# Feed-forward of an adaLN block: turning the normalised rows by DMA transposes of 16-bit halves instead of TensorE products with the identity

## The chip, the cores and the metric

The kernel runs on one core of a Trainium2 chip. The metric is the device time of one execution in microseconds; the time before is 1782.2 us, the median of three runs (1780.37 to 1782.49). The profile comes from one further execution of 1780.5 us, whose span from the first to the last instruction is 1778.9 us. Engines are named as in the profile: PE multiplies matrices, DVE, ACT and POOL work on rows of numbers, SP issues DMAs.

## The reference, cut to what matters

```python
x = L0_attn_x                                     # (2, 4096, 512) float32
h = _layernorm(x) * (1 + ca) + sa
x = x + ga * attention(h)                         # gated linear attention, not touched by the change
h = _layernorm(x) * (1 + cb) + sb
x = x + gb * ffn(h)

def ffn(x):
    x_prev = concatenate([zeros, x[:, :-1, :]], axis=1)       # the row before, in the same sequence
    xr = mu_r * x + (1 - mu_r) * x_prev
    xk = mu_k * x + (1 - mu_k) * x_prev
    r = sigmoid(xr @ W_r.T)
    k = square(relu(xk @ W_k.T))
    return r * (k @ W_v.T)
```

All is float32. The layer norm takes mean and variance over the 512 columns of a row.

## The kernel before, in words

The 8192 rows are cut into 32 blocks of 256 rows, a block into two chunks of 128 rows (one row to a partition). The attention goes through all 32 blocks first and stores x into a scratch tensor in the chip's memory; the feed-forward goes through them again, m = 0 to 31, and is the part that the change touches. In the code a block of the feed-forward has the number n = 32 + m where the layer norm counts both passes (`NB` is 32).

Every engine has its own stream of instructions, written out by hand in the order in which it runs, and waits on semaphores. There is no scheduler: the functions named `ffn_body(m)`, one per engine, are the order. The first two blocks of the feed-forward are mixed with the end of the attention (`crossing`), and `ffn_body(m)` runs for m = 1 to 31.

One block of the feed-forward goes like this, with the lines of the kernel before as the profile gives them. SP loads the rows into `xs` (L110), one of four buffers. DVE takes their statistics (L117, L125, L128), POOL the reciprocal root (L133), and DVE writes the normalised rows to `xn` (L139), rows on partitions. PE turns them, so that columns lie on partitions: eight products of a 128 by 128 piece with the identity (`turn_xn`, L1349) into two banks of PSUM. ACT scales and shifts the result by the modulation (`h2_affine`, L480, four instructions, PSUM to SBUF) into `h2`. From here everything is columns on partitions. DVE forms the difference to the row before (`dd`, L991), `xk` and `xr` from it (L1000, four instructions each), and splits them, with ACT, into a high part of reduced precision and the rest (ACT L569 writes the high part, DVE L1013 the low part), since each product is made as high*high + high*low + low*high. PE multiplies: `fk` (48 products of 256 columns), `fr` and `fv` (24 products of 512 columns each), all at L1341. Between `fk` and `fv`, ACT takes relu and square (L574, L580) and the high part `ka_hi` (L587), DVE the low part `ka_lo` (L1025). ACT takes the sigmoid of `fr` (L592), POOL multiplies it by the gate (`gate_b`, L394), DVE by the result of `fv` (L1031), POOL adds the rows of `xs` to it (`add3`, L401), SP stores (L300).

The work is pipelined by one block and more: while PE multiplies for block m, PE turns and the other engines prepare the rows of block m+1, and DVE normalises those of block m+2. `xn`, `h2`, `dd`, `xk` and `xr` have one buffer each.

A way of turning rows without PE exists in the attention already: POOL copies a chunk of `og` into `og_halves` (L407), all the lower 16-bit halves of the numbers first and then all the upper ones; SP starts a DMA transpose of the 128 by 1024 halves (L343); ACT joins the halves to 32-bit numbers again (L513).

Of the kernel before, what the change touches and what calls it, by code (L numbers as in the profile page):

```python
# [28 lines left out]
U16 = mybir.dt.uint16  # L29
# [116 lines left out]


def closing(n):
    return n % BPB == BPB - 1
# [26 lines left out]
def blocks(nc, at, sem, wait, env):  # L176
# [11 lines left out]
    with ExitStack() as ctx:  # L188
# [58 lines left out]
             for name, kb in (("k", 30), ("r", 46), ("v", 62))}  # L247
# [7 lines left out]
        ka = [at(f"ka_{part}", [P, KT, TB], 190 + 4 * i, F32R) for i, part in enumerate(("hi", "lo"))]  # L255
        xr = [at(f"xr_{part}", [P, KT, TB], 198 + 4 * i, F32R) for i, part in enumerate(("hi", "lo"))]
        KK, RR, FV, TT = (bank[4], bank[5]), (bank[2], bank[3]), (lbank[1], lbank[0]), (bank[0], bank[1])

        mm = {n: sem(ctx, f"mm_{n}") for n in ("t1", "q", "k", "v", "g1", "gate", "lvl", "kt", "o", "ds", "t2", "wo",
                                               "fk", "fr", "fv")}  # L260
        h_full, q_sig, k_f, v_sb, g1_hi, gate_sb, kt_sb, ogt_hi, merged_act, qf_sb = (
            sem(ctx, n) for n in ("h_full", "q_sig", "k_f", "v_sb", "g1_hi", "gate_sb", "kt_sb", "ogt_hi", "merged_act", "qf_sb"))
# [28 lines left out]
        with nc.Block() as block:  # L291
            @block.sync
            def _(sp):
# [43 lines left out]
                mod_load(GB)  # L337

                def turn_og(n, ch):

                    sp.wait_ge(og_halved, 2 * n + ch + 1)
                    wait(sp, mm["wo"], 2 * (n - 1) + ch + 1)
                    sp.dma_start_transpose(halvesT[:, ch, :, :], halves[:, ch, :]).then_inc(og_turned[ch], 16)  # L343

                for n in range(2 * NB - 1):
# [4 lines left out]
                    if n + 2 < 2 * NB:  # L350
                        wait(sp, x_out[n % 2], 16 * (n // 2))
                        sp.wait_ge(ln["stat"], n + 1)
                        ln_load(sp, ln, xf if n + 2 < NB else x2d, n + 2)
                    if n == 0:
                        sp.wait_ge(wo_centred, 1)
                        sp.dma_start(wod.rearrange("(k p) n -> p k n", p=P), w_raw["o"][:, :, :]).then_inc(wo_saved, 16)
# [27 lines left out]
            def _(pool):  # L384
# [33 lines left out]
                def crossing():  # L418
# [6 lines left out]
                    for ch in range(NC):  # L425
                        add3(0, ch)

                def ffn_body(m):
                    if m + 2 < NB:
                        ln_rstd(pool, ln, mhalf, NB + m + 2)  # L430
                    for ch in range(NC):
                        gate_b(m, ch)
                    for ch in range(NC):
                        add3(m, ch)
# [29 lines left out]
            def _(act):  # L464
                def h_affine(n):

                    act.wait_ge(h_lo, n) if n > 0 else None
                    for k in range(KT):
                        if k % 2 == 0:
                            act.wait_ge(mm["t1"], 2 * n + k // 2 + 1)  # L470
                        src = bank[5 - 5 * (k // 2)][:, (k % 2) * TB:(k % 2 + 1) * TB]
                        act.activation(hF[:, k, :], src, ACT.Identity, scale=scl[0][:, n // BPB, k:k + 1],  # L472
                                       bias=sft[0][:, n // BPB, k:k + 1]).then_inc(h_full, 1)

                def h2_affine(m, banks):
                    act.wait_ge(halo, m + 1)
                    for k in range(KT):
                        if k % 2 == 0:
                            act.wait_ge(mm["t1"], 2 * (NB + m) + k // 2 + 1)
                        last = act.activation(h2[:, k, 1:TB + 1], banks[k // 2][:, (k % 2) * TB:(k % 2 + 1) * TB], ACT.Identity,  # L480
                                              scale=scl[1][:, m // BPB, k:k + 1], bias=sft[1][:, m // BPB, k:k + 1])
                    last.then_inc(h_sb, 1)
# [202 lines left out]

                def ffn_body(m):
                    if m > 1:
                        for pair in range(2):
                            relu_of(m, pair)
                            square(m, pair)  # L690
                        for pair in range(2):
                            ka_high(m, pair)
                    if m + 1 < NB:
                        h2_affine(m + 1, TT)
                    for ch in range(NC):
                        r_sigmoid(m, ch)
# [51 lines left out]
            def _(dve):  # L748
# [284 lines left out]
                def apply_next(n):  # L1033
                    dve.wait_ge(mm["t1"], 2 * n)
                    ln_apply(dve, ln, n)
# [189 lines left out]
                def ffn_body(m):  # L1225
                    n = NB + m
                    if m > 1:
                        for pair in range(2):
                            ka_low(m, pair)
                        if m + 2 < NB:  # L1230
                            ln_stats(dve, ln, n + 2)
                    if m + 1 < NB:
                        shift(m + 1, "k")
                        shift(m + 1, "r")
                        if m > 1 and m + 2 < NB:
                            ln_var(dve, ln, n + 2)
                        low(m + 1, "k")
                        low(m + 1, "r")
                    if m == 1:
                        ln_stats(dve, ln, n + 2)  # L1240
                        ln_var(dve, ln, n + 2)
                    if m + 2 < NB:
                        apply_next(n + 2)
# [92 lines left out]
            def _(pe):  # L1336
# [292 lines left out]
                def ffn_body(m):  # L1629
                    if m > 1:  # L1630
                        pe.wait_ge(xk_lo, m + 1)
                        for d in range(KT):
                            if d % 2 == 0:
                                pe.wait_ge(relu, 2 * (m - 1) + d // 2 + 1)
                            fk_rows(m, d)
                    if m + 1 < NB:
                        pe.wait_ge(h_sb, m + 1)
# [112 lines left out]
```

## Time and profile before

| | |
|---|---|
| median of the runs shown | 1782.2 us |
| the profiled execution, its span | 1780.5 us, 1778.9 us |
| PE busy (share of the span) | 1760.4 us (99%) |
| DVE busy | 1521.7 us (86%) |
| ACT busy | 829.3 us (47%) |
| POOL busy | 364.1 us (20%) |
| chain that ended last, by engine | PE 94%, DVE 5% |

The first part of the page gives the busy time of each engine; the chain is the work followed back from the last instruction, at each step to what released it. A share over the whole span mixes the attention and the feed-forward, so the stretch of the feed-forward has to be looked at by itself.

### The profile page before, as it was taken

Reading aid. Unit: us, or ns where it says so; the run is one execution under the profiler, and the core shown is the slowest. Engines: PE = TensorE matmul, PEld = TensorE weight load, DVE = VectorE, ACT = ScalarE, POOL = GpSimd, SP = SyncE. Lnnn points to the kernel's source line nnn. Section 1 sums busy time; section 2 is a strip of 40 time slices with the busy share of each in tenths; the row PEclk is TensorE's granted clock in tenths of the full one; section 3 lists DMA queues with packets and bytes.
Section 4 is the critical chain, followed back from the end, with each engine's and each line's share of the span. In section 5 each row is a group of like instructions: output and inputs, shape, how many; then the busy total and the mean of one; then the engine's idle time right before and its main releaser. Section 6 shows DMA issues by size and latency. Waiting matters only on the chain.

```text
span 1778.9 us, 45434 instructions
## 1 busy us (share of the span) xinstructions
PE 1760.4 (99%) x18909; PEld 1583.8 (89%) x18909; DVE 1521.7 (86%) x3483; ACT 829.3 (47%) x1493; POOL 364.1 (20%) x303
## 2 busy tenths in 40 slices
PE   9999999999999999999999999998999999999999
PEld 7888989989999899989999899977889898989888
DVE  7898989989899899989898889998777778787875
ACT  4444444444444544444444544444454545445453
POOL 1000111101110111101110111102434343434443
PEclk9999999999999999999999999999999999999999
DMA  6122113211221112311121112211221211111110
GB/s 237 49 61 60 38 37 80 54 37 38 43 66 38 37 39 58 98 38 37 43 67 37 38 38 55 55 49 47 73 72 48 72 52 68 60 60 60 60 60 36
DMA packets 107700, 102.02 MB, mean 57 GB/s; under 512 B 65748, under 2 KB 67560, under 8 KB 107496
## 3 DMA queue, kind: packets, MB, share of 16 engines
q1 hardware_dynamic: 107480, 99.11, 19.6%
q8 instruction: 150, 2.46, 0.6%
q14 instruction: 54, 0.44, 0.1%
q10 hardware_dynamic: 16, 0.00, 0.0%
HBM read 48.77 MB, written 34.60 MB: 47 GB/s over the span
## 4 chain that ended last, share of the span: by engine, by line
PE 94%; DVE 5%; issue 1%; ACT 0%; DVEq 0%; ACTq 0%
PE bank L1341 64%; PE lvl L1341 9%; PE bank L1448 3%; PE bank L1349 3%; PE bank L1455 3%; PE bank L1447 3%; PE lvl L1416 3%; PE bank L1439 1%; PE lvl L1399 1%; PE lvl L1434 1%; PE lvl L1428 1%; PE bank L1674 0%; PE bank L1667 0%; DVE xk L1000 0%; DVE K L931 0%
## 5 line engine op out<-in xcount | busy, mean ns | idle before, releaser
L133 POOL TENSOR_TENSOR ln_rs<-ln_ve,mhalf 128x2 f32<-128x2 f32 x64 | 82.8, 1293 | 865.5 <-DVE ln_ve L128 865.5
L1341 PE MATMUL bank<-hT_hi,wq_hi 128*128 128x256 f32 x512 | 148.2, 289 | 1.4 <-DVE hT_lo L759 1.2
L407 POOL COPY og_halves<-og 128x1024 uint16<-128x1024 uint16 x60 | 65.6, 1093 | 407.5 <-DVE og L956 407.5
L1341 PE MATMUL bank<-hT_hi,wk_hi 128*128 128x256 f32 x512 | 148.2, 289 | 0.0
L1341 PE MATMUL bank<-xk_hi,fk_hi 128*128 128x256 f32 x512 | 145.1, 283 | 0.6 <-DVE xk_lo L1013 0.6
L1341 PE MATMUL bank<-hT_hi,wq_lo 128*128 128x256 f32 x512 | 144.9, 283 | 0.0
L1341 PE MATMUL bank<-hT_lo,wk_hi 128*128 128x256 f32 x512 | 144.9, 283 | 0.0
L1341 PE MATMUL bank<-xk_hi,fk_lo 128*128 128x256 f32 x512 | 144.9, 283 | 0.0
L1341 PE MATMUL bank<-xk_lo,fk_hi 128*128 128x256 f32 x512 | 144.9, 283 | 0.0
L1341 PE MATMUL bank<-hT_lo,wq_hi 128*128 128x256 f32 x512 | 144.8, 283 | 0.0
L1341 PE MATMUL bank<-hT_hi,wk_lo 128*128 128x256 f32 x512 | 144.7, 283 | 0.0
L1025 DVE TENSOR_TENSOR ka_lo<-rl,ka_hi 128x512 fp32r<-128x512 f32 x64 | 41.4, 687 | 112.3 <-ACT ka_hi L587 112.3
L574 ACT ACTIVATE rl<-bank 128x512 f32<-128x512 f32 x64 | 38.2, 597 | 194.3 <-PE bank L1341 194.3
L139 DVE TENSOR_SCALAR xn<-xs,ln_mv,ln_rs 128x512 f32<-128x512 f32 x128 | 124.8, 1016 | 1.7 <-POOL ln_rs L133 1.7
L486 ACT ACTIVATE QX<-bank 128x512 f32<-128x512 f32 x64 | 38.3, 599 | 188.3 <-PE bank L1341 188.3
L472 ACT ACTIVATE hF<-bank,sft,scl 128x256 f32<-128x256 f32 x128 | 61.8, 564 | 100.5 <-PE bank L1349 99.5
L1341 PE MATMUL bank<-wo_hi,ogT_hi 128*128 128x512 f32 x256 | 106.3, 415 | 0.6 <-DVE ogT_lo L803 0.4
L1341 PE MATMUL bank<-fr_hi,xr_hi 128*128 128x512 f32 x256 | 103.2, 403 | 3.5 <-DVE xr_lo L1013 3.5
L1341 PE MATMUL bank<-wv_hi,hT_hi 128*128 128x512 f32 x256 | 104.3, 408 | 0.0
L394 POOL TENSOR_TENSOR r<-r,gab 128x512 f32<-128x512 f32 x64 | 101.2, 1601 | 11.7 <-ACT r L592 11.7
L1341 PEld LDWEIGHTS bank<-hT_hi,wq_hi 128*128 128x128 f32 x512 | 98.0, 191 | 4.5 <-DVE hT_lo L759 1.4
L1341 PE MATMUL bank<-wo_lo,ogT_hi 128*128 128x512 f32 x256 | 100.7, 393 | 0.0
(234 smaller groups left out, 5754.0 us busy)
## 6 DMA issues: line engine op xcount, KB each, us to landing
xs<-in_L_attn_x SPq DMA_DIRECT2D x32, 512.0 KB, 3.9
x_scratch<-xs SPq DMA_DIRECT2D x32, 512.0 KB, 3.4
xs<-x_scratch SPq DMA_DIRECT2D x32, 512.0 KB, 3.6
out<-xs SPq DMA_DIRECT2D x31, 512.0 KB, 2.8
mod_raw<-in_L_wmod SPq DMA_DIRECT2D x6, 1024.0 KB, 7.3
raw_q<-in_L_attn_wq SPq DMA_DIRECT2D x2, 512.0 KB, 4.9
raw_k<-in_L_attn_wk SPq DMA_DIRECT2D x1, 1024.0 KB, 5.8
raw_v<-in_L_attn_wv SPq DMA_DIRECT2D x1, 1024.0 KB, 6.7
```

Of the source, the lines that this page charges most:

```text
L133: pool.tensor_tensor(out=ln["rs"][:, :], in0=ln["ve"][:, :], in1=mhalf[:, :], op=ALU.pow).then_inc(ln["rstd"], 1)
L139: last = dve.tensor_scalar(ln["xn"][:, ch, :], chunk(ln, n, ch), ln["mv"][:, ch, 0:1], ln["rs"][:, ch:ch + 1], ALU.subtract, ALU.mult)
L394: pool.tensor_tensor(out=r[:, ch, :], in0=r[:, ch, :], in1=gab[:, m // BPB + B, :], op=ALU.mult).then_inc(r_gb, 1)
L407: pool.tensor_copy(halves[:, ch, :].rearrange("p (two e) -> p two e", two=2), og[n % 2][:, ch, :].bitcast(U16).rearrange("p (e two) -> p t ...
L472: act.activation(hF[:, k, :], src, ACT.Identity, scale=scl[0][:, n // BPB, k:k + 1], bias=sft[0][:, n // BPB, k:k + 1]).then_inc(h_full, 1)
L1025: dve.tensor_tensor(out=ka[1][:, 2 * pair:2 * pair + 2, :], in0=rl[:, 2 * pair:2 * pair + 2, :], in1=ka[0][:, 2 * pair:2 * pair + 2, :].bi ...
L1341: last = pe.matmul(dst, lhs(a, s), rhs(b, s), start=(t == 0), stop=(t == len(terms) - 1))
L1349: last = pe.transpose(banks[k // 2][:, col:col + P], xn[:, ch, k * P:(k + 1) * P], ident[:, :])
L1416: last = pe.matmul(dst[quad, :, g, :], K[par][:, g, quad], rhs, start=True, stop=True)
L1447: pe.matmul(bank[2][:, h * P:(h + 1) * P], Qf[:, g, :], S[ch][:, h, :], start=True, stop=False)
L1448: last = pe.matmul(bank[2][:, h * P:(h + 1) * P], A[:, g, :], V[par][:, ch, h * P:(h + 1) * P], start=not from_state, stop=True)
L1455: last = pe.matmul(bank[3 + ch][:, h * P:(h + 1) * P], Kt[:, ch, h, :], V[par][:, ch, h * P:(h + 1) * P], start=True, stop=True)
```

## The change

For the feed-forward's blocks 3 to 31 (`by_dma(n)` is n >= 35) the eight products of `turn_xn` are no longer issued. In their place POOL copies each of the two chunks of `xn` into 16-bit halves (`f_split`), SP starts one DMA transpose for each chunk (`turn_f`), and ACT joins the halves (`f_join`) and then scales and shifts from SBUF (`h2_scaled`, four instructions, which take the place of `h2_affine`).

The orders of DVE, ACT and POOL in `ffn_body` are changed with it. On SP the two transposes of block m+1 stand between the load of block m+2 and the store of block m-1.

```diff
+def by_dma(n):
+    return n >= NB + 3
+
+def dma_before(n):
+    return sum(by_dma(j) for j in range(n))
+
+def pe_before(n):
+    return n - dma_before(n)
...
+        f_halves = at("f_halves", [P, NC, 2 * E], 174, U16)
+        f_halvesT = at("f_halves_turned", [P, NC, 2 * KT, P], 160, U16)
+        xnT = at("xn_turned", [P, NC, KT, P], 170)
...
+                def turn_f(n, ch):
+                    sp.wait_ge(xn_halved, NC * dma_before(n) + ch + 1)
+                    wait(sp, xn_joined, NC * (dma_before(n) - 1) + ch + 1)
+                    sp.dma_start_transpose(f_halvesT[:, ch, :, :], f_halves[:, ch, :]).then_inc(xn_turned[ch], 16)
...
+                    if NB + 2 < n + 1 < 2 * NB:
+                        for ch in range(NC):
+                            turn_f(n + 1, ch)
...
+                def f_split(n, ch):
+                    pool.wait_ge(ln["xn_ready"], n + 1)
+                    wait(pool, xn_turned[ch], 16 * dma_before(n))
+                    pool.tensor_copy(f_halves[:, ch, :].rearrange("p (two e) -> p two e", two=2),
+                                     xn[:, ch, :].bitcast(U16).rearrange("p (e two) -> p two e", two=2)).then_inc(xn_halved, 1)
+
                 def ffn_body(m):                         # POOL
                     if m + 2 < NB:
                         ln_rstd(pool, ln, mhalf, NB + m + 2)
+                    if 1 < m < NB - 2:
+                        for ch in range(NC):
+                            f_split(NB + m + 2, ch)
                     for ch in range(NC):
                         gate_b(m, ch)
+                    if m == 1:
+                        for ch in range(NC):
+                            f_split(NB + m + 2, ch)
...
+                def f_join(m, ch):
+                    n = NB + m
+                    act.wait_ge(xn_turned[ch], 16 * (dma_before(n) + 1))
+                    act.wait_ge(h_sb, m)
+                    act.copy(xnT[:, ch, :, :].rearrange("p k t -> p (k t)").bitcast(U16).rearrange("p (e two) -> p two e", two=2),
+                             f_halvesT[:, ch, :, :].rearrange("p (two k) t -> p two (k t)", two=2)).then_inc(xn_joined, 1)
+
+                def h2_scaled(m):
+                    for ch in range(NC):
+                        f_join(m, ch)
+                    act.wait_ge(halo, m + 1)
+                    act.wait_ge(xn_joined, NC * (dma_before(NB + m) + 1))
+                    for k in range(KT):
+                        last = act.activation(h2[:, k, 1:TB + 1].rearrange("p (c t) -> p c t", c=NC), xnT[:, :, k, :], ACT.Identity,
                                               scale=scl[1][:, m // BPB, k:k + 1], bias=sft[1][:, m // BPB, k:k + 1])
                     last.then_inc(h_sb, 1)
...
                 def ffn_body(m):                         # ACT
+                    if 2 < m < LAST:
+                        h2_scaled(m + 1)
...
-                    if m + 1 < NB:
+                    if m == 1:
                         h2_affine(m + 1, TT)
+                    if m == 2:
+                        h2_scaled(m + 1)
...
                 def apply_next(n):
-                    dve.wait_ge(mm["t1"], 2 * n)
+                    dve.wait_ge(mm["t1"], 2 * pe_before(n))
+                    wait(dve, xn_halved, NC * dma_before(n))
...
                 def ffn_body(m):                         # DVE
                     n = NB + m
+                    early = 2 < m < LAST
+                    if m > 1 and m + 2 < NB:
+                        ln_stats(dve, ln, n + 2)
+                        ln_var(dve, ln, n + 2)
+                    if early:
+                        shift(m + 1, "k")
+                        if m + 2 < NB:
+                            apply_next(n + 2)
                     if m > 1:
                         for pair in range(2):
                             ka_low(m, pair)
-                        if m + 2 < NB:
-                            ln_stats(dve, ln, n + 2)
+                    if m == 2:
+                        apply_next(n + 2)
                     if m + 1 < NB:
-                        shift(m + 1, "k")
+                        if not early:
+                            shift(m + 1, "k")
                         shift(m + 1, "r")
-                        if m > 1 and m + 2 < NB:
-                            ln_var(dve, ln, n + 2)
                         low(m + 1, "k")
                         low(m + 1, "r")
                     if m == 1:
                         ln_stats(dve, ln, n + 2)
                         ln_var(dve, ln, n + 2)
-                    if m + 2 < NB:
                         apply_next(n + 2)
...
-                    if m + 1 < NB:                       # PE
+                    if m == 1:
                         pe.wait_ge(h_sb, m + 1)
                         turn_xn(NB + m + 1, TT)
```

On DVE one block stood so before, from the low part `ka_lo` of block m to the product with `fv` (L1031); the names are those of the section on the kernel, `rl` is the squared relu, `vec` holds the factors mu.

```order
L1025 TENSOR_TENSOR ka_lo<-rl,ka_hi 128x512 x2
L117 BN_STATS ln_st<-xs 128x6 x2
L991 TENSOR_TENSOR dd<-h_144 128x1024
L1000 SCALAR_TENSOR_TENSOR xk_148<-dd,vec,h_144 128x256 x4
L1000 SCALAR_TENSOR_TENSOR xr_150<-dd,vec,h_144 128x256 x4
L1008 COPY h_144<-h_144 128x4
L125 BN_AGGR ln_mv<-ln_st 128x2 x2
L128 TENSOR_SCALAR ln_ve<-ln_mv 128x2
L1013 TENSOR_TENSOR xk_lo<-xk_148,xk_hi 128x1024
L1013 TENSOR_TENSOR xr_lo<-xr_150,xr_hi 128x1024
L139 TENSOR_SCALAR xn<-xs,ln_mv,ln_rs 128x512 x2
L1031 TENSOR_TENSOR r<-lvl,r 128x512 x2
```

And so in the changed kernel, for the blocks m = 3 to 29 (every line number behind the diff's first place is some 70 higher; L1053, L1062, L1075, L1087 and L1093 are the L991, L1000, L1013, L1025 and L1031 of before):

```order
L117 BN_STATS ln_st<-xs 128x6 x2
L125 BN_AGGR ln_mv<-ln_st 128x2 x2
L128 TENSOR_SCALAR ln_ve<-ln_mv 128x2
L1053 TENSOR_TENSOR dd<-h_144 128x1024
L1062 SCALAR_TENSOR_TENSOR xk_148<-dd,vec,h_144 128x256 x4
L139 TENSOR_SCALAR xn<-xs,ln_mv,ln_rs 128x512 x2
L1087 TENSOR_TENSOR ka_lo<-rl,ka_hi 128x512 x2
L1062 SCALAR_TENSOR_TENSOR xr_150<-dd,vec,h_144 128x256 x4
L1070 COPY h_144<-h_144 128x4
L1075 TENSOR_TENSOR xk_lo<-xk_148,xk_hi 128x1024
L1075 TENSOR_TENSOR xr_lo<-xr_150,xr_hi 128x1024
L1093 TENSOR_TENSOR r<-lvl,r 128x512 x2
```

The statistics, `dd`, `xk` and the normalising (L139) have moved ahead of `ka_lo`; `xr` stays behind it, and the normalising no longer stands at the block's end.

On ACT, from the high part `ka_hi` of block 2 to the sigmoids of block 3, before:

```order
L587 CAST ka_hi<-rl 128x512 x2
L480 ACTIVATE h_144<-bank,sft_56,scl_54 128x256 x4
L592 ACTIVATE r<-bank 128x512 x2
L569 CAST xk_hi<-xk_148 128x1024
L569 CAST xr_hi<-xr_150 128x1024
L574 ACTIVATE rl<-bank 128x512
L580 ACTIVATE rl<-rl 128x512
```

The same place in the changed kernel (L645, L650, L627, L632 and L638 are the L587, L592, L569, L574 and L580 of before; L529 is `f_join`, L538 the scaling from SBUF):

```order
L645 CAST ka_hi<-rl 128x512 x2
L529 COPY xn_turned<-f_halves_turned 128x2x512 x2
L538 ACTIVATE h_144<-xn_turned,sft_56,scl_54 128x256 x4
L650 ACTIVATE r<-bank 128x512 x2
L627 CAST xk_hi<-xk_148 128x1024
L627 CAST xr_hi<-xr_150 128x1024
L529 COPY xn_turned<-f_halves_turned 128x2x512 x2
L538 ACTIVATE h_144<-xn_turned,sft_56,scl_54 128x256 x4
L632 ACTIVATE rl<-bank 128x512
L638 ACTIVATE rl<-rl 128x512
```

In block 2 the joins and the scaling stand behind `ka_hi`, where the scaling stood; from block 3 on they stand ahead of the relu of the block, right behind `xr_hi`. With that block 2 of the changed kernel has them twice, once for block 3 and, at its end, for block 4.

## Rows read from the trace of the kernel before

**Rows 1.** Windows: stretch, its length, busy (count) PE, PEld, DVE, ACT, POOL, clock, DMA.

```profile
1268.00:1768.00 500.00, 499.80 (x2972) 445.77 (x2971) 385.88 (x643) 242.40 (x399) 207.60 (x143) 1.00 0.17 59
```

**Rows 2.** Chain of waits in order, one block: start, length, what.

```profile
1512.95 5.75 PE bank L1341 x48
1518.70 0.87 PE bank L1349 x8
1519.58 5.47 PE bank L1341 x24
1525.04 5.44 PE lvl L1341 x24
```

**Rows 3.** Timeline of PE, and L1349 by line: start, length, instruction, count.

```profile
1518.42 0.28 PE L1341 MATMUL bank<-xk_hi,fk_lo 128*128 128x256 f32 x1
...
1519.33 0.47 PE L1341 MATMUL bank<-fr_hi,xr_hi 128*128 128x512 f32 x1
...
L1349 PE MATMUL bank<-ident,xn x232: 272/273/273, 1255.5 to 1747.2; 128*128 128x128 f32 x116
```

**Rows 4.** Timeline of DVE in one block; idle time in brackets.

```profile
1503.01 1.29 DVE L1025 TENSOR_TENSOR ka_lo<-rl,ka_hi 128x512 fp32r<-128x512 f32 x2 [3.72 <-ACT ka_hi L587]
...
1505.41 1.21 DVE L991 TENSOR_TENSOR dd<-h 128x1024 f32<-128x1024 f32 x1
1506.66 1.68 DVE L1000 SCALAR_TENSOR_TENSOR xk<-dd,vec,h 128x256 f32<-128x256 f32 x4
1508.24 1.67 DVE L1000 SCALAR_TENSOR_TENSOR xr<-dd,vec,h 128x256 f32<-128x256 f32 x4
...
1512.66 2.96 DVE L139 TENSOR_SCALAR xn<-xs,ln_mv,ln_rs 128x512 f32<-128x512 f32 x2
```

**Rows 5.** Timeline of POOL in the same block.

```profile
1512.14 3.20 POOL L394 TENSOR_TENSOR r<-r,gab 128x512 f32<-128x512 f32 x2
1516.30 2.54 POOL L401 TENSOR_TENSOR xs<-xs,r 128x512 f32<-128x512 f32 x2 [0.96 <-DVE r L1031]
```

**Rows 6.** Timeline of ACT in the same block.

```profile
1503.40 1.92 ACT L480 ACTIVATE h<-bank,sft,scl 128x256 f32<-128x256 f32 x4
...
1509.95 1.06 ACT L569 CAST xr_hi<-xr 128x1024 fp32r<-128x1024 f32 x1 [0.53 <-DVE xr L1000]
```

**Rows 7.** Timelines of POOL and DVE at two places, and DVE alone.

```profile
708.23 1.16 POOL L407 COPY og_halves<-og 128x1024 uint16<-128x1024 uint16 x1 [6.40 <-DVE og L956]
...
708.39 1.25 DVE L866 TENSOR_TENSOR Tot<-Tot 128x128 f32<-128x128 f32 x1
709.55 0.38 DVE L867 TENSOR_TENSOR TS<-Tot 128x128 f32<-128x128 f32 x1
...
1751.36 1.84 POOL L394 TENSOR_TENSOR r<-r,gab 128x512 f32<-128x512 f32 x1 [4.59 <-ACT r L592]
...
1752.08 3.62 DVE L1000 SCALAR_TENSOR_TENSOR xk<-dd,vec,h 128x256 f32<-128x256 f32 x4
...
517.08 0.99 DVE L139 TENSOR_SCALAR xn<-xs,ln_mv,ln_rs 128x512 f32<-128x512 f32 x2
```

**Rows 8.** Split, transpose and join by line, times in ns.

```profile
L407 POOL COPY og_halves<-og x60: 1036/1086/1157, 76.2 to 1146.4; 128x1024 uint16<-128x1024 uint16 x60
...
DMA to landing us min/median/max: 3.0/3.1/5.0
...
L513 ACT COPY og<-og_halves_turned x60: 1345/1362/1382, 80.4 to 1152.6; 128x1024 uint16<-128x1024 uint16 x60
```

**Rows 9.** Timelines and chain around the second block: ACT, DVE, chain of PE.

```profile
1256.91 1.13 ACT L587 CAST ka_hi<-rl 128x512 fp32r<-128x512 f32 x2
...
1259.95 1.21 DVE L991 TENSOR_TENSOR dd<-h 128x1024 f32<-128x1024 f32 x1
...
1264.92 1.22 DVE L1013 TENSOR_TENSOR xk_lo<-xk,xk_hi 128x1024 fp32r<-128x1024 f32 x1
...
1267.48 5.75 PE bank L1341 x48
```

More of the change, by code:

```diff
@@ L260, in blocks @@
                                                "fk", "fr", "fv")}
+        xn_halved, xn_joined = (sem(ctx, n) for n in ("xn_halved", "xn_joined"))
+        xn_turned = [sem(ctx, f"xn_turned{n}") for n in range(NC)]
         h_full, q_sig, k_f, v_sb, g1_hi, gate_sb, kt_sb, ogt_hi, merged_act, qf_sb = (
@@ L469, in h_affine @@
                         if k % 2 == 0:
-                            act.wait_ge(mm["t1"], 2 * n + k // 2 + 1)
+                            act.wait_ge(mm["t1"], 2 * pe_before(n) + k // 2 + 1)
                         src = bank[5 - 5 * (k // 2)][:, (k % 2) * TB:(k % 2 + 1) * TB]
@@ L478, in h2_affine @@
                         if k % 2 == 0:
-                            act.wait_ge(mm["t1"], 2 * (NB + m) + k // 2 + 1)
+                            act.wait_ge(mm["t1"], 2 * pe_before(NB + m) + k // 2 + 1)
                         last = act.activation(h2[:, k, 1:TB + 1], banks[k // 2][:, (k % 2) * TB:(k % 2 + 1) * TB], ACT.Identity,
+                                              scale=scl[1][:, m // BPB, k:k + 1], bias=sft[1][:, m // BPB, k:k + 1])
+                    last.then_inc(h_sb, 1)
+                def f_join(m, ch):
[11 more added lines that the diff above has]
+                        last = act.activation(h2[:, k, 1:TB + 1].rearrange("p (c t) -> p c t", c=NC), xnT[:, :, k, :], ACT.Identity,
                                               scale=scl[1][:, m // BPB, k:k + 1], bias=sft[1][:, m // BPB, k:k + 1])
```

## The prediction

> **What bounds the kernel now.** I read the page first: PE is busy 99% of the span, so the question is whether PE's time in the stretch concerned is work or waiting. The windows answer that for 500 us in the middle of the feed-forward: PE 499.8 us busy at a granted clock of 1.00, DVE 385.9, ACT 242.4, POOL 207.6 [rows 1]. The chain of waits then shows what one block is made of: 5.75 us of `fk`, 0.87 of the turning, 5.47 of `fr`, 5.44 of `fv`, with no other engine between them [rows 2]. That is 17.53 us a block, all of it PE. DVE comes second with 385.88/500 of it, 13.5 us, and stands idle 3.72 us a block, ahead of `ka_lo` [rows 4]. So time taken from PE is gained as long as nothing else needs more than what is left, and DVE has the smallest reserve.
>
> **What is removed.** 232 products at L1349 [rows 3], eight in each of 29 blocks. The chain gives eight of them 0.87 us [rows 2]; from the timeline, `fr` starts 0.91 us after the last product of `fk` [rows 3], where 5.75/48 = 0.12 is the usual step, so 0.79. The first `fr` product also shows 0.47 us where the chain's step is 5.47/24 = 0.23, so I take the chain's figure: 29 x 0.87 = 25.2 us, with 29 x 0.79 = 22.9 as the lower end. A block would then need 17.53 - 0.87 = 16.66 us of PE.
>
> **What is added, engine by engine.** The attention makes the same three steps with the same shapes [rows 8]: a split on POOL takes 1.04 us undisturbed, a transpose lands 3.1 us after its issue (5.0 at most), a join on ACT takes 1.36. For two chunks POOL gets 2.1 us more a block and ACT 2.7. ACT's 242.4/500 of a block is 8.5, so it comes to 11.2 of 16.66; POOL comes from 7.3 to 9.4. Neither is full. The scaling reads SBUF now; no row shows that form, and between nothing gained and half a microsecond lost I keep the 1.92 us for four [rows 6]. On SP, what is queued behind the transposes is the store of block m-1, and that waits for `add3`, which POOL does after the splits in question anyhow; nothing is delayed. On ACT, what stands behind a join that waits is the relu of the block, and through it `ka_lo` and `fv`. DVE's new wait (the old rows must have been split before `xn` is overwritten) was met a block earlier.
>
> **POOL and DVE disturb each other.** This is where the change can cost. A DVE sum of 128x128 that began during a POOL split took 1.25 us, the like one behind it 0.38; POOL's split ran from 708.23 to 709.39, and DVE ended 0.25 later [rows 7]. The four `xk` instructions took 3.62 us in the one block in which both `gate_b` fell on them [rows 7], instead of 1.68 [rows 4]: 1.94 lost to two POOL instructions. The normalising takes 2.96 us in the feed-forward, where `gate_b` runs at the same time [rows 4, 5], and 0.99 alone [rows 7]. So while a POOL instruction runs, a DVE instruction of these kinds stands still until POOL's ends, and POOL's can stand likewise (one `gate_b` there took 1.84 us, where an `add3` takes 1.27). The rows show standing still, not slowing down.
>
> The Trainium skill has a rule to this (page "SBUF — State Buffer", section "Who interferes with whom"): a DVE instruction with two inputs in SBUF and a GpSimd instruction that reads SBUF share a port pair that one of them holds for its whole length, and the other "fully blocks". By that rule, with which the trace agrees, something speaks against this change, which gives POOL two more such instructions and lays them and both `gate_b` beside `ka_lo` and `xr`, which have two inputs in SBUF. Without it, the sum below would keep only the 2.3 us of the start, 1757.6 us in the profiled execution; with it, it comes to 1761.4.
>
> **The ring of the new order.** The orders in which DVE, ACT and POOL now stand make one closed chain for each block: `xr_hi`, two joins, the scaling, `dd`, `xk`, the normalising, then `ka_lo` and `xr` interlocked with the two splits and the two `gate_b`, and again `xr_hi`. With every piece in full and no overlap:
> 1.06 (`xr_hi`) + 2 x 1.36 + 1.92 [rows 6, 8] + 1.21 + 1.68 (`dd`, `xk`) [rows 4] + 0.99 (normalising alone) [rows 7] + 1.29 (`ka_lo`) + 2 x 1.04 (splits) + 1.67 (`xr`) + 2 x 1.27 (`gate_b`, at the length of an undisturbed `add3`, 2.54 for two [rows 5]) = 17.16 us.
> From that goes what overlaps. A DVE instruction released by POOL ended 0.25 us later, instead of taking 0.38: 0.13 saved, four times a block, 0.5. Consecutive DVE instructions start 0.1 us before the one ahead has ended (`xk` starts at 1506.66 with 1.68, `xr` at 1508.24 [rows 4]): about 0.2 in all. To it come five hand-overs between engines at some 0.05 (`xr` ends at 1509.91, `xr_hi` starts at 1509.95 [rows 4, 6]): 0.25. That leaves 16.7 us, against PE's 16.66: the two are level. The ring passes 27 times, so 27 x 0.04 = 1.1 us; its ends are 0 (a ring under 16.66) and, without the overlaps, 27 x 0.50 = 13.5.
>
> **The start of it.** In block 2 the joins come only after `ka_hi`, which ends at 1256.91 + 1.13 = 1258.04 [rows 9]. Two joins and the scaling are done at 1262.68, and `dd`, which started at 1259.95, starts 2.73 later. `xk_lo` ended at 1264.92 + 1.22 = 1266.14, and PE now wants it at 1267.48 - 0.87 = 1266.61: 0.47 of reserve, so PE stands for 2.3 us. The sigmoids of block 2 come late by as much, and `gate_b` with them, right on `xk` (1.94 by rows 7), and a split on `dd` (up to 1.04). Lower end 2.3, upper 5.2; I take 5.0, since both POOL pairs have the time to fall there. As the ring has hardly a reserve, PE doesn't get this back, nor does it need to: it is paid once.
>
> **The sum.** 1780.5 (the profiled execution) - 25.2 + 5.0 + 1.1 = 1761.4 us. The median of the runs stood 1.7 above that execution, so 1763 is what I predict for the runs.
>
> **Rivals.**
> *The ring is the bound at its full length, 17.16 us.* For: the DVE idle time in front of `ka_lo` says little now, since DVE's waiting sits inside its instructions. Against: the overlaps are seen in rows. 1780.5 - 25.2 + 5.0 + 13.5 = 1773.8, in runs 1775.5.
> *PE alone bounds, and the start costs only what the joins cost.* For: ACT and POOL have 5 and 7 us to spare. Against: it needs splits and `gate_b` to miss `xk` and `dd`. 1780.5 - 25.2 + 2.3 = 1757.6, in runs 1759; without any loss 1757.
> *Slower: POOL holds up DVE once more in every block.* The place is `add3` of the block before, which takes 2.54 us right ahead of `dd`; if its second half falls on `dd`, the full ring is 17.16 + 1.27 = 18.43, and 27 x 1.77 = 47.8 us are lost: 1780.5 - 25.2 + 5.0 + 47.8 = 1808, in runs 1810. It decides against the change from a ring of 16.66 + (25.2 - 5.0)/27 = 17.41 on, 0.7 above mine. Against it: between the last sum of a block and `dd` stand the statistics, which give `add3` time.
> *Late transposes.* Behind the second split the ring still has `xr`, two `gate_b`, `xr_hi` and a join to do, 1.67 + 2.54 + 1.06 + 1.36 = 6.6 us, before the second join needs its data; a transpose that lands in 3.1 or 5.0 us is hidden. Only from 6.6 on does each microsecond cost 27.
>
> **Chances.** My forecast 0.58, with a range of its own of 1759.5 to 1768; the full ring 0.14; PE alone 0.13; slower by `add3` 0.09; late transposes 0.03; something that takes back all but nothing 0.03. About 0.2%, 3.6 us, is what a measurement of this kernel can tell from no change. Faster by more: 0.58 + 0.13 + 0.13 of the full ring's 0.14 = 0.84. Slower by more: 0.08 of the 0.09 and the 0.03 of the transposes, 0.11. Within: the remaining 0.05. The range of 1756 to 1779 leaves out the slower cases and a little below PE alone.
>
> **What would show it.** In the profile after: steps of 16.7 us from one `fk` to the next; `fr` starting 0.12 us behind the last product of `fk`; one gap of some 5 us on PE ahead of `fk` of block 3; the normalising at about 1 us for two; `ka_lo` and `xr` drawn out by some 4 us a block, with splits and `gate_b` on top of them; transposes landing in 3 to 5 us. I am wrong if steps are 17.2 or more, with PE waiting for `xk_lo` in every block, or if the join waits for its DMA.

## The result, and the profile after

The changed kernel takes 1760.45 us (median of four runs, 1760.39 to 1762.67), against 1781.31 before (median of four, 1780.37 to 1782.49). The ratio is 0.9888, with a 95% interval of 0.9874 to 0.9902: 20.9 us less. The profiled execution took 1760.39 us, 20.1 less than that of before, with a span of 1758.6.

The chain of waits of the changed kernel in the middle of the feed-forward (start, length, what), to be held against [rows 2]:

```profile
1505.47 11.22 PE bank L1410 x72
1516.69 5.44 PE lvl L1410 x24
1522.13 11.22 PE bank L1410 x72
```

`fk` and `fr` are one piece now, 11.22 = 5.75 + 5.47 us, and with `fv` a block takes 16.66 us, where it was 17.53. PE does nothing but these products. The windows show the same for 450 us, in the columns of [rows 1]: PE is busy all the time, at a granted clock of 1.00. The first row is the start, the 30 us around `fk` of block 3: PE busy 25.71 of 30, so it stood for 4.3 us.

```profile
1260.00:1290.00 30.00, 25.71 (x135) 22.38 (x135) 26.15 (x40) 20.73 (x30) 16.64 (x13) 0.94 0.35 94
1290.00:1740.00 450.00, 450.00 (x2596) 398.89 (x2595) 387.02 (x614) 296.41 (x428) 234.81 (x188) 1.00 0.34 92
```

DVE over one block and a little more (idle time in brackets), to be held against [rows 4]:

```profile
1491.12 1.22 DVE L1053 TENSOR_TENSOR dd<-h 128x1024 f32<-128x1024 f32 x1
1492.38 1.68 DVE L1062 SCALAR_TENSOR_TENSOR xk<-dd,vec,h 128x256 f32<-128x256 f32 x4
1493.97 1.00 DVE L139 TENSOR_SCALAR xn<-xs,ln_mv,ln_rs 128x512 f32<-128x512 f32 x2
1496.41 1.79 DVE L1087 TENSOR_TENSOR ka_lo<-rl,ka_hi 128x512 fp32r<-128x512 f32 x2 [1.44 <-ACT ka_hi L645]
1498.12 2.70 DVE L1062 SCALAR_TENSOR_TENSOR xr<-dd,vec,h 128x256 f32<-128x256 f32 x4
1500.85 1.22 DVE L1070 COPY h<-h 128x4 f32<-128x4 f32 x1
1501.98 1.21 DVE L1075 TENSOR_TENSOR xk_lo<-xk,xk_hi 128x1024 fp32r<-128x1024 f32 x1
...
1505.51 0.69 DVE L1093 TENSOR_TENSOR r<-lvl,r 128x512 f32<-128x512 f32 x1 [0.58 <-PE lvl L1410]
```

The normalising (L139) takes 1.00 us instead of 2.96, since `gate_b` no longer runs beside it. In exchange `ka_lo` takes 1.79 instead of 1.29, `xr` 2.70 instead of 1.67, and the copy of the last column for the next block (L1070, four numbers a partition) 1.22 instead of 0.17. DVE waits 1.44 us for `ka_hi` and 0.58 for `fv`: both times for PE, the one through ACT. POOL in the same stretch shows what drew the three out, the splits (L459) beside `ka_lo`, one `gate_b` (L421) beside `xr`, the other beside the copy:

```profile
1495.03 2.02 POOL L459 COPY f_halves<-xn 128x1024 uint16<-128x1024 uint16 x2 [2.13 <-DVE xn L139]
1498.03 1.32 POOL L421 TENSOR_TENSOR r<-r,gab 128x512 f32<-128x512 f32 x1 [0.97 <-ACT r L650]
1500.74 1.30 POOL L421 TENSOR_TENSOR r<-r,gab 128x512 f32<-128x512 f32 x1 [1.39 <-ACT r L650]
1505.01 2.56 POOL L428 TENSOR_TENSOR xs<-xs,r 128x512 f32<-128x512 f32 x2 [2.97 <-DVE r L1093]
```

ACT, with the joins (L529) and the scaling from SBUF (L538), which takes 2.08 us where it took 1.92 from PSUM [rows 6]:

```profile
1502.45 2.57 ACT L529 COPY xn_turned<-f_halves_turned 128x1024 uint16<-128x1024 uint16 x2
1505.12 2.08 ACT L538 ACTIVATE h<-xn_turned,sft,scl 128x256 f32<-128x256 f32 x4
```

The transposes, by tile (a group is followed by its shortest, median and longest instruction in ns): the joins waited for them once, 0.2 us.

```profile
L529 ACT COPY xn_turned<-f_halves_turned x58: 1333/1351/1367, 1258.0 to 1720.3; 128x1024 uint16<-128x1024 uint16 x58
...
  DMA f_halves_turned<-f_halves: 0.2, 1
...
DMA to landing us min/median/max: 3.1/3.2/4.8
```

And the start. DVE in block 2 of the changed kernel, to be held against [rows 9]: `dd` started at 1262.77, 2.82 us later than before, `xk` took 3.62 instead of 1.68, and PE waited for `xk_lo` (last row, from the list of waits in the feed-forward: who waited for whom, us, times, longest).

```profile
1262.77 1.22 DVE L1053 TENSOR_TENSOR dd<-h 128x1024 f32<-128x1024 f32 x1 [2.31 <-ACT h L538]
1264.03 3.62 DVE L1062 SCALAR_TENSOR_TENSOR xk<-dd,vec,h 128x256 f32<-128x256 f32 x4
...
1269.34 1.22 DVE L1075 TENSOR_TENSOR xk_lo<-xk,xk_hi 128x1024 fp32r<-128x1024 f32 x1
```

```profile
PE bank L1410 <- DVE xk_lo L1075: 4.3, 1, 4.3
```

The wait is not all that the start costs. In the 7.8 us behind it the granted clock of PE was 0.80, a mean between its two levels of 1.2 and 2.4 GHz (columns of [rows 1]), and `fk` of block 3 took 7.21 us from its first product to the first of `fr`, instead of 5.75. That is 1.5 us more, some 5.8 us in all.

```profile
1270.60:1278.40 7.80, 7.79 (x51) 7.70 (x52) 7.68 (x15) 5.84 (x9) 4.27 (x3) 0.80 0.19 69
```

### The profile page after: what moved, and what is told of

Same layout as the page of the kernel before. It is cut to its first block, busy times and chain, and to the rows that moved or that the text cites. A ratio compares the mean times of both kernels' runs of the same rounds, so it can differ in the third digit from the quotient of the medians.

```text
span 1758.6 us, 45285 instructions
## 1 busy us (share of the span) xinstructions
PE 1736.2 (99%) x18677; PEld 1559.8 (89%) x18677; DVE 1544.2 (88%) x3483; ACT 905.6 (51%) x1551; POOL 409.2 (23%) x361
## 4 chain that ended last, share of the span: by engine, by line
PE 94%; DVE 5%; issue 1%; ACT 0%; DMA 0%; POOL 0%; SPq 0%; DVEq 0%; ACTq 0%
PE bank L1410 65%; PE lvl L1410 9%; PE bank L1517 3%; PE bank L1524 3%; PE bank L1516 3%; PE lvl L1485 3%; PE bank L1418 2%; PE bank L1508 1%; PE lvl L1468 1%; PE lvl L1503 1%; PE lvl L1497 1%; PE bank L1743 0%; DVE xn L139 0%; PE bank L1736 0%; DVE xk L1062 0%
## 5 line engine op out<-in xcount | busy, mean ns | idle before, releaser
L1410 PEld LDWEIGHTS bank<-xk_hi,fk_hi 128*128 128x128 f32 x512 | 98.8, 193 | 6.8 <-DVE xk_lo L1075 5.6
L421 POOL TENSOR_TENSOR r<-r,gab 128x512 f32<-128x512 f32 x64 | 85.8, 1342 | 80.5 <-ACT r L650 80.5
L1410 PE MATMUL bank<-fr_lo,xr_hi 128*128 128x512 f32 x256 | 100.7, 393 | 0.0
L428 POOL TENSOR_TENSOR xs<-xs,r 128x512 f32<-128x512 f32 x62 | 79.7, 1300 | 88.8 <-DVE r L1093 88.7
```

The lines of the kernel that those rows point to most:

```text
L421: pool.tensor_tensor(out=r[:, ch, :], in0=r[:, ch, :], in1=gab[:, m // BPB + B, :], op=ALU.mult).then_inc(r_gb, 1)
L428: pool.tensor_tensor(out=dst, in0=dst, in1=r[:, ch, :], op=ALU.add).then_inc(x3, 1)
L1410: last = pe.matmul(dst, lhs(a, s), rhs(b, s), start=(t == 0), stop=(t == len(terms) - 1))
```

## The experiments

All are edits of the changed kernel; the runs of before beside them had medians of 1780.55 to 1780.61 us.

**e1, the old orders with DMA transposes.** `h2_scaled(m + 1)` stands behind `ka_hi` in every block, `f_split` behind `gate_b`, and DVE's `ffn_body` is that of before.

```diff
                 def ffn_body(m):                         # ACT
-                    if 2 < m < LAST:
-                        h2_scaled(m + 1)
...
-                    if m == 2:
+                    if 1 < m < LAST:
                         h2_scaled(m + 1)
```

> The DMA transposes stay, but DVE, ACT and POOL keep the orders of the kernel before (joins and scaling behind ka_hi, splits behind gate_b). Theory A, the moved orders are needed, because the joins make h2 late: in the trace before, dd started at 1505.41 and h2 was ready at 1505.32; two joins of 1.29 put h2 2.6 us later, xk_lo would end at some 1514.1 instead of 1511.6, and fk wants it at 1512.79 - 0.87 = 1511.92, so 2.2 us of waiting in each of 28 blocks, and up to 1.9 more where both gate_b fall on xk: 1760 + 28 x 2.2 to 4.1 = 1822 to 1875 us, slower than before. Rival B, the products taken from PE are the whole of it and the orders hardly matter: 1755 to 1765 us.

1870.9 us, ratio 1.0506 (1.0485 to 1.0527): 90 us slower than before. PE waits for `xk_lo` in every block, and from one `fk` to the next it is 20.62 us; the timeline of PE in e1 has these two starts:

```profile
1493.40 0.58 PE L1399 MATMUL bank<-xk_hi,fk_hi 128*128 128x256 f32 x1 [2.35 <-DVE xk_lo L1070]
...
1514.02 0.39 PE L1399 MATMUL bank<-xk_hi,fk_hi 128*128 128x256 f32 x1 [2.29 <-DVE xk_lo L1070]
```

Theory A holds in its first part: the wait is 2.3 us a block, 2.2 were expected. Taking the products from PE is worth nothing without the new places of the joins, `dd` and `xk`. But the far end of its range was reached in another way than it said: `xk` takes 1.67 us in the blocks looked at, so `gate_b` does not fall on it. What came on top is PE's clock. Behind the waits `fk` took 7.2 to 7.4 us in 13 of the 17 blocks between 1300 and 1640 us, and 5.85 in the other four; the first row is one of the 13, with a granted clock of 0.79, the second is the mean of 450 us (windows of e1):

```profile
1493.40:1501.20 7.80, 7.80 (x51) 7.71 (x52) 5.12 (x5) 1.57 (x3) 7.45 (x7) 0.79 0.20 38
1290.00:1740.00 450.00, 395.82 (x2110) 346.60 (x2109) 304.60 (x506) 244.73 (x352) 203.07 (x154) 0.94 0.29 78
```

**e2, the new orders without DMA transposes.** `by_dma` is never true; PE turns block m+1 ahead of `fk` of block m, from block 3 on.

```diff
 def by_dma(n):
-    return n >= NB + 3
+    return n < 0
...
                 def ffn_body(m):                         # PE
+                    if 2 < m < LAST:
+                        pe.wait_ge(h_sb, m + 1)
+                        turn_xn(NB + m + 1, TT)
                     if m > 1:
                         pe.wait_ge(xk_lo, m + 1)
```

> The new orders of DVE and ACT (scaling, dd, xk and normalising early in the block), but PE turns the rows as before, from block 3 on ahead of fk instead of behind it; no splits, no DMA transposes, no joins. Theory A, PE's own work sets the time of every block: 5.75 + 0.87 + 5.47 + 5.44 = 17.53 us a block as before, so 1780 to 1785 us. Rival C, part of the gain comes from the orders themselves (the normalising takes 1.0 us instead of 2.96): 1765 to 1775 us.

1780.4 us, ratio 0.9999 (0.9990 to 1.0009): no difference from before. The 2 us that DVE saves on the normalising are worth nothing as long as PE has the same to do. With e1 this says that each half of the change alone gains nothing or loses, and both together gain 21 us.

**e7, the removed products put back idle.** Eight products that nothing reads and nothing waits for.

```diff
+                    if 1 < m < LAST:
+                        for k in range(2 * KT):
+                            pe.transpose(TT[k // 4][:, k % 4 * P:(k % 4 + 1) * P], ident[:, :], ident[:, :])
                     pe.wait_ge(xr_lo, m + 1)
```

> The changed kernel with eight products of the identity with itself, into the two banks that are free now, between fk and fr of blocks 2 to 30 (29 times); nothing reads them and nothing waits for them. It gives the price of the removed products alone. Theory A, PE bounds every block: 29 x 0.87 = 25.2 us by the chain of waits, 29 x 0.79 = 22.9 by the starts in the timeline, less up to 0.9 where PE waits anyhow in block 2: 1782.5 to 1785.7 us. Rival E, the ring of DVE, ACT and POOL is the bound or level with PE, and some of the added PE time is hidden in it: under 1780 us.

1786.27 us, ratio 1.0030 (1.0019 to 1.0041). The two ratios differ by 0.0142 of 1781 us, 25.3 us; the medians by 25.8. That is 0.87 to 0.89 us a block, the chain's figure and not the 0.79 between the starts, and the chain of e7 has the old 17.53 us from one `fk` to the next:

```profile
1502.27 5.75 PE bank L1410 x48
1508.02 0.87 PE bank L1710 x8
...
1519.80 5.75 PE bank L1410 x48
```

PE bounds, and the added time is hidden in one block only: ahead of `fk` of block 3 PE waits 3.4 us instead of 4.3. e7 does PE's work of before with the new start, and its median is 5.7 us above that of before: 3.4 of wait and 1.5 of a slower `fk` (7.3 us) are 4.9 of it.

**e4, a shorter `fv`, so that the ring shows.**

```diff
-                            fv_rows(ch)
+                            fv_rows(ch, ((0, 0), (1, 0)) if 2 < m < LAST - 1 else ((0, 0), (0, 1), (1, 0)))
```

> In blocks 3 to 29 the product fv leaves out its terms of the high part of ka with the low part of the weights: 8 of 24 products, 8 x 0.227 = 1.82 us of PE a block, so PE alone would need 14.84 instead of 16.66. All other engines do the same as in the changed kernel. What the step from one fk to the next becomes is the length of whatever stands behind PE. Theory A, the ring has the reserve that DVE's idle time shows (1.44 us ahead of ka_lo and 0.58 ahead of the last sum): step 14.84 to 15.2, 1760.4 - 27 x 1.8 to 1.5 = 1711 to 1721 us. Rival E, the ring is 16.66 to 16.7 us long, level with PE, as the prediction had it: step 16.6, 1758 to 1761 us.

1743.19 us, ratio 0.9788 (0.9774 to 0.9803): 17.3 us less than the changed kernel, where A expected 39 to 49 and E next to nothing. Neither was right. The chain of e4 no longer runs through PE:

```profile
1500.31 1.24 DVE dd L1053
1501.57 0.61 DVE xk L1062 x2
...
1502.37 0.88 DVE xk L1062 x2
1503.25 0.91 DVE xn L139 x2
1504.16 1.20 DVE ka_lo L1087 x2
1505.36 5.23 DVE xr L1062 x4
1510.72 0.85 issue
1511.57 2.60 ACT xn_turned L529 x2
...
1514.77 1.58 ACT h L538 x3
1516.37 1.24 DVE dd L1053
```

From `dd` at 1500.31 to `dd` at 1516.37 it is 16.06 us. That is the ring of the prediction, and here it bounds, as every piece starts where the one before it ends; the issue of 0.85 is `xr_hi`. In the changed kernel it has 16.66 - 16.06 = 0.60 us of reserve, not the 2.0 that DVE stands idle. The reason is in `xr`: 5.23 us in this chain, 2.70 in the changed kernel. As the ring comes earlier against PE, most of the two splits and both `gate_b` fall on `xr`, and DVE's idle time turns into standing still.

A second path ends level with this one, and neither theory had it: DVE's own order. Between 1300 and 1690 us DVE of e4 is busy 385.34 of 390 us and waits for no engine. In the block shown its last instruction ahead of `dd` (L128, 0.55 us beside the end of `add3` and 0.17 without it) ends at 1516.31, and ACT's scaling at 1516.34 (timelines of DVE and ACT in e4):

```profile
1515.76 0.55 DVE L128 TENSOR_SCALAR ln_ve<-ln_mv 128x2 f32<-128x2 f32 x1
...
1514.26 2.08 ACT L538 ACTIVATE h<-xn_turned,sft,scl 128x256 f32<-128x256 f32 x4
```

So 16.06 us is the length of both. By these rows, shortening one of them alone would gain next to nothing; that was not tried.

**e5, each split twice.**

```diff
+                    pool.tensor_copy(halves[:, ch, :].rearrange("p (two e) -> p two e", two=2),
+                                     xn[:, ch, :].bitcast(U16).rearrange("p (e two) -> p two e", two=2))
                     pool.tensor_copy(f_halves[:, ch, :].rearrange("p (two e) -> p two e", two=2),
```

> Each split is made twice, the first time into a scratch tile: two more POOL copies a block, 2.0 us more on POOL, beside ka_lo and xr. Theory A, the reserve of some 2 us in the ring takes them: 1760 to 1765 us, with ka_lo and xr drawn out further. Rival E, no reserve: each POOL instruction in the ring lengthens it by its 1.04 us, 28 x 2.07 = 58 us: some 1818 us.

1784.18 us, ratio 1.0018 (1.0008 to 1.0027): 23.7 us more than the changed kernel, between the two. `dd` starts at 1506.70 and at 1524.16 in its chain, a ring of 17.46 us:

```profile
1506.70 1.14 DVE dd L1055
...
1511.65 4.72 DVE xr L1064 x4
1516.39 1.15 DVE h L1072
...
1524.16 1.14 DVE dd L1055
```

The rows left out are DVE's too (`xk_lo`, `xr_lo`, the last sums, the statistics): this is DVE's own order, with DVE busy 446.31 of 450 us, and no longer the ring through ACT, whose scaling ends 0.7 us ahead of `dd`. Two more copies lengthen DVE's block by 1.40 us over the 16.06 of e4, and 0.80 of that exceeds PE's 16.66: 28 x 0.80 = 22.4, most of the 23.7. So two more POOL copies a block, 2 us of an engine that is busy for half of the time, would have eaten the whole gain.

**e9, the ring of e4 with splits of four numbers a row.**

```diff
+                    part = slice(0, E if n < NB + 5 else 2)
-                    pool.tensor_copy(f_halves[:, ch, :].rearrange("p (two e) -> p two e", two=2),
-                                     xn[:, ch, :].bitcast(U16).rearrange("p (e two) -> p two e", two=2)).then_inc(xn_halved, 1)
+                    pool.tensor_copy(f_halves[:, ch, :].rearrange("p (two e) -> p two e", two=2)[:, :, part],
+                                     xn[:, ch, :].bitcast(U16).rearrange("p (e two) -> p two e", two=2)[:, :, part]).then_inc(xn_halved, 1)
```

> As e4 (fv short by 1.82 us in blocks 3 to 29, so that the ring shows), and from block 5 on each split copies 4 numbers of a row instead of 1024, so the rest of the halves stays what it was in block 4. Everything waits for the same things as before. In e4 the ring was 16.06 us, and xr in it took 5.30 us instead of 1.67. Theory A, POOL's copies stand in the ring because ka_lo and xr stand still while they run: without them the ring loses up to 2.1 us and PE's 14.84 bounds: step 14.8 to 15.2, 1712 to 1722 us. Rival G, the copies run beside DVE without holding it up, and xr is drawn out by gate_b alone: step 16.0 as in e4, 1743 us.

1711.8 us, ratio 0.9613 (0.9599 to 0.9628): theory A. The chain is PE alone again, 11.22 + 3.63 = 14.85 us a block:

```profile
1506.07 3.63 PE lvl L1411 x16
1509.69 11.22 PE bank L1411 x72
1520.91 3.63 PE lvl L1411 x16
```

POOL has the same instructions waiting for the same things, and only the numbers that the splits move are gone. With them the ring was 16.06, without them under 14.85. So the splits do stand in DVE's way, by more than 1.2 us a block in the ring. Part of that is what follows from them: in e9 `xr` is done at 1506.43 and the second `gate_b` starts behind it, at 1506.78, while in e4 both `gate_b` fall on `xr`. e9 does not divide the two.

**e6, each transpose twice.**

```diff
-                    sp.dma_start_transpose(f_halvesT[:, ch, :, :], f_halves[:, ch, :]).then_inc(xn_turned[ch], 16)
+                    sp.dma_start_transpose(f_halvesT[:, ch, :, :], f_halves[:, ch, :]).then_inc(xn_first[ch], 16)
+                    sp.wait_ge(xn_first[ch], 16 * (dma_before(n) + 1))
+                    sp.dma_start_transpose(f_halvesT[:, ch, :, :], f_halves[:, ch, :]).then_inc(xn_turned[ch], 16)
```

> Each DMA transpose is made twice, one after the other has landed, to the same place, and the joins wait for the second. From the first issue to the second chunk's landing that is 4.4 + 3.1 + 3.1 = 10.6 us instead of 1.3 + 3.1 = 4.4, so 6.2 us later. In the trace the second join starts at 1503.8 and its data landed at 1500.5, 3.3 us ahead: the second join comes 2.9 us late. Theory A, that is taken by the reserve of the ring (dd waited 0.5 us for nothing, ka_lo 1.4 for ka_hi, and xk_lo ended 2.3 us before fk wanted it): 1760 to 1770 us. Rival E, no reserve: 28 x 2.9 = 81 us more, some 1841 us. Rival F, a transpose that is hidden up to 6.6 us behind the second split, as the prediction had it: landing 10.6 - 0.95 us behind it is 3 us too late, so the same as E.

1867.8 us, ratio 1.0491 (1.0471 to 1.0511): 107 us more, beyond E and F. The timeline of DVE in e6 has `ka_lo` at a distance of 20.09 us, 3.4 over PE's 16.66, with the wait for the joins between:

```profile
1491.11 1.29 DVE L1090 TENSOR_TENSOR ka_lo<-rl,ka_hi 128x512 fp32r<-128x512 f32 x2
...
1507.43 1.23 DVE L1056 TENSOR_TENSOR dd<-h 128x1024 f32<-128x1024 f32 x1 [4.12 <-ACT h L541]
...
1511.20 1.28 DVE L1090 TENSOR_TENSOR ka_lo<-rl,ka_hi 128x512 fp32r<-128x512 f32 x2
```

The block shown is one of the shorter ones: from `dd` at 1282.94 to `dd` at 1835.87, 27 blocks on, the steps are 19.5 to 22.0 us and 20.48 in the mean. 27 x 3.82 is 103 us of the 107, and the wait ahead of `fk` of block 3 is 10.3 us instead of 4.3. What I had missed is a second ring: normalising, splits, transposes, joins, scaling, `dd`, `xk`, and the next normalising. A transpose's time stands in it, and reserves that lie elsewhere (`ka_lo` waiting for `ka_hi`) don't help it. In the changed kernel this second ring is short enough: its 58 joins waited for a transpose once, 0.2 us.

**e3 and e8, the start.** Both begin with block 4, so that block 3 is still turned by PE and scaled from PSUM; e8 also puts the normalising of block 4 behind `xk` of block 3.

```diff
 def by_dma(n):
-    return n >= NB + 3
+    return n >= NB + 4
...
-                    if m == 2:
-                        apply_next(n + 2)                # DVE, ahead of shift: e3 keeps it here
                     if m + 1 < NB:
                         if not early:
                             shift(m + 1, "k")
+                        if m == 2:                       # e8
+                            apply_next(n + 2)
```

> The DMA transposes begin with block 4 instead of block 3; block 3 is still turned by PE, and ACT scales it from PSUM behind ka_hi of block 2 as before. Theory A, the gap of 4.4 us on PE ahead of fk of block 3 comes from the joins of block 3 standing late, behind ka_hi, so it goes and one turning of 0.87 comes back: 1760.4 - 4.4 + 0.9 = 1756.9 us, with up to 1 us lost where the splits of block 4 fall on dd of block 3. Rival D, the gap is the price of pulling dd and xk some 7 us forward in the block, whichever block does it, and only moves to fk of block 4: 1760 to 1762 us.

> As e3 (DMA transposes from block 4 on), and in block 2 the normalising of block 4 comes behind xk of block 3 instead of ahead of dd. In e3 PE still waited 1.9 to 2.3 us ahead of fk of block 3, and dd of that block took 2.04 us instead of 1.22 and xk 4.40 instead of 1.68, with splits and gate_b on top of them. Theory A, these collisions are the rest of the gap: the splits come later and miss dd and xk, the gap goes to 0 to 0.5 us, and the time is 1.5 to 2.3 us under e3's: 1757 to 1757.8 us. Rival D, what is left is the price of pulling the work forward: as e3, 1759 us or more, with a gap ahead of fk of block 4.

> The changed kernel itself, unchanged, as the measure for e8 on the same chip: 1760 to 1762 us by every theory.

e3: 1759.27 us, ratio 0.9879 (0.9865 to 0.9894). e8: 1760.58, 0.9885 (0.9871 to 0.9900). The changed kernel again, on e8's chip: 1761.49, 0.9888 (0.9872 to 0.9905). All three intervals overlap: no version beats the changed kernel by more than these runs can tell. The profiles tell more. In the 30 us around `fk` of block 3 (windows of e3, then of e8) PE is busy 28.14 and 26.75 us, against 25.71:

```profile
1260.00:1290.00 30.00, 28.14 (x155) 24.32 (x154) 29.61 (x43) 18.99 (x28) 17.34 (x12) 1.00 0.37 103
```

```profile
1260.00:1290.00 30.00, 26.75 (x148) 22.60 (x147) 25.97 (x40) 16.38 (x23) 17.87 (x12) 1.00 0.33 88
```

In e3 PE stands 1.9 us instead of 4.3 and its granted clock stays at 1.00; for that it pays 0.9 for one more turning. In e8 the gap ahead of `fk` of block 3 is gone, but PE waits at another place, for `ka_lo`, ahead of `fv` (waits of e8 from 1225 to 1330 us):

```profile
PE lvl L1405 <- DVE ka_lo L1082: 2.5, 1, 2.5
```

In e8 the splits come later, beside `xr`, the copy and `xk_lo`, take 4.47 us instead of 2.02, and the joins of block 4 wait 4.9 us for their transposes. Behind that PE waits another 0.8 ahead of `fk` of block 4.

What blurs the runs lies ahead of the change: `fk` of block 2 starts at 1249.50 us in one trace of the changed kernel and at 1251.89 in the other. From there to PE's last piece (12 products) it is 504.6 and 504.7 us in these two, 501.7 in e3 and 503.6 in e8. By these traces, one each, e3 is 3 us faster than the changed kernel, near the 3.5 of its theory A: PE waits nowhere else in it, so the gap did not just move, as D had it. In e8 the gap did move, to `fv` of block 3 and `fk` of block 4, and e8 is 2 us slower than e3, where its theory A had it faster. Spreading the shift over several blocks was not tried.

## Why the prediction was right

It said 1763 us in the runs and 1761.4 in the profiled execution; measured were 1760.45 and 1760.39. By its steps:

- **The products removed.** 25.2 us expected, 25.3 to 25.8 by e7, and steps of 16.66 us after 17.53. The choice of the chain's 0.87 over the 0.79 between the starts was right.
- **The three steps added.** As read from the attention: splits of 1.04 us, joins of 1.35, landings of 3.1 to 4.8 with a median of 3.2. The scaling from SBUF, for which no row stood, takes 2.08 instead of 1.92.
- **POOL and DVE stand still for each other.** Right, and e9 shows it by taking the splits' data away. But the figure in the text was too high: `ka_lo` and `xr` should be drawn out by some 4 us a block, and it is 0.5 + 1.0, with another 1.05 on the copy of the last column, which the prediction didn't look at. The splits fall mostly into the time in which DVE waits for `ka_hi`, and `gate_b` follows the sigmoids, so PE, not the split ahead of it. Where the ring bounds, in e4, `xr` alone is drawn out by 3.6.
- **The ring.** 16.7 us by the sum, 16.06 measured in e4. So the ring and PE were not level, and the 1.1 us for it was not paid. Taken apart in e4: `dd`, `xk`, the normalising and `ka_lo` take 1.26 + 1.68 + 0.91 + 1.20 = 5.05 us from start to start, and the sum had 5.17; `xr_hi`, the joins and the scaling 5.65, and the sum had 5.70; `xr` with what stood on it 5.36, and the sum had 2 x 1.04 + 1.67 + 2 x 1.27 = 6.29, less 0.5 + 0.2 - 0.25 for overlaps. The term that was too long is this one: the first split begins beside `ka_lo` and is half over when `xr` starts. DVE's own order, which ends level with the ring in e4 and bounds in e5, the prediction didn't add up.
- **The start.** 5.0 us of waiting expected, 4.3 measured, from the causes named: `dd` came 2.82 us late (2.73 expected) and `xk` lost 1.94, the very figure of [rows 7]; the split that might have fallen on `dd` (up to 1.04) did not. The lower clock behind the wait, 1.5 us more, was not in the prediction. The whole start cost some 5.8.
- **The sum.** That the profiled execution came within 1.0 us of 1761.4 is in part luck: the 1.1 us put in for the ring were not paid, and the start cost 0.8 more than the 5.0. The two errors have opposite signs.
- **From the profiled execution to the runs.** I added 1.7 us, because the median of three runs stood that much above the profiled one. With more runs the median of before was 1780.6 to 1781.3, beside 1780.5: the 1.7 was chance of three runs, and it is most of the 2.5 us by which 1763 was too high.
- **Late transposes.** That they are hidden was right. That only 6.6 us behind the second split would begin to hurt held in e6 only roughly (landing 9.4 behind it, so 2.8 expected, and each block 3.8 longer in the mean), because the ring in question is another one.

Of the rivals, the full ring of 17.16 us is excluded by e4. "PE alone" was right in its first half, as the steps are PE's 16.66 us and nothing else, and wrong in the second: the start cost more than the 2.3 us of the joins. Slower by `add3` didn't come, as the statistics do give it time: `add3` (L428) starts at 1505.01 and ends at 1507.57, `dd` starts at 1507.79. It is close, by 0.2 us, and in e4 the last of the statistics does run beside the end of `add3` (0.55 us instead of 0.17).

The section of the Trainium skill that I weighed against the change (page "SBUF — State Buffer", section "Who interferes with whom") also names copies among the instructions that can contend with GpSimd. The trace agrees in its smallest instruction: the copy of four numbers took 1.22 us beside a `gate_b` and 0.17 without. The words "fully blocks", which the prediction quotes, stand there for DVE's two-port modes; of an instruction with two inputs in SBUF the section says that it contends.

## What to carry to other kernels

Where one engine bounds without a gap, what is taken from it is gained only up to the length of the next closed ring of work, so add up that ring over all engines, from start to start, before moving anything; in this case each half of the change alone gave 0 or lost 90 us. Idle time in a timeline is not reserve: DVE had 2.0 us a block and the ring 0.6, because work that comes earlier meets other work. Measure a ring by shortening the engine that hides it, and look which other path ends level with it. A wait of the bounding engine can cost more than its length: here 4.3 us of waiting brought 1.5 us of slower products.

## What the runs showed of the hardware that was not expected

A DVE copy of four numbers a partition waited out a whole POOL product of 128x512, 1.05 us. A split that copies four 16-bit numbers a partition on POOL still took 0.64 us (1.27 for two, in e9), against 1.04 for 1024. And the granted clock of PE did not follow every idle time: between 1290 and 1740 us it was 0.94 in e1 (PE busy 395.82 of 450 us) and 0.97 in e6 (391.78), means between its two levels of 1.2 and 2.4 GHz, but 1.00 in e4 (423.85) and e5 (437.40).
